# Leaves and partial products of a triangular solve in four column groups

## The chip, the cores and the metric

The kernel runs on one core of a Trainium2 chip. The metric is the device time of one execution in microseconds. The engines are TensorE (PE, with its weight loads as PEld), VectorE (DVE), ScalarE (ACT), GpSimd (POOL) and SyncE (SP), which issues transfers. PE writes to PSUM only, 128 partitions wide.

## What is computed

Four layers stand one behind another: a linear attention, a gated feed-forward layer, a second attention and a mixture of experts. The change lies in the second attention, of which this is the core:

```
# 64 heads (4 batches x 16), 1024 rows, head size 16
logits = einsum('bhqd,bhkd->bhqk', q, k) * scale
probs  = softmax(logits + causal_mask, axis=-1)
L      = eye(s) - tril(probs, -1)
rhs    = diagonal(probs)[..., None] * v
A      = solve_triangular(L, rhs, lower=True)
```

All of it is fp32; the logits are made from bf16 parts of q and k. The rows of A are solved in order: row i needs all rows of A before it, weighted by the probabilities of row i.

## The kernel before

**Tiling.** The stage `softmax_and_solve` works in 16 steps, named p: two halves of 32 heads (HEADS2), and in each half 8 blocks of 128 query rows. Within a block the 128 rows are cut into four leaves of 32 rows (LEAF), named q. A step consists of these tasks, each a namedtuple in the list that `solve_plan` makes:

- *measure*: the scores of one head against all keys up to the block, the row maximum on VectorE (L1175), the exponential with its sum on ScalarE (L1297). There are 32 for each block, made two steps ahead.
- *own*: the scores of the block against itself, transposed, for eight heads at a time (L1380, with the causal mask added by L1382), and their exponential into `own_T` (L1315). There are four for each block.
- *past* and *next*: the scores of the block against the keys of earlier blocks (L1392), their exponential (L1321, L1326) and the products with the rows of A already solved (*products*, L1405; *gather*, L1417). The products go to PSUM in four groups of columns of the array: the head's number modulo 4 gives the group (`slot_of`), and the group gives the 32 partitions of PSUM in which the result lands.
- *turn_u*: four by four transposes back (L1425), then the right side of the block is made (L1248).
- *leaves*: VectorE takes the four 32x32 diagonal blocks of each head out of `own_T` (L1211); GpSimd inverts them by 31 steps of elimination (L1161, L1165); *inverse* is VectorE's transpose of the result (L1217).
- *leaf* q: for each of 32 heads one matmul of the 32x32 inverse with the 32x16 right side (L1434), into the same rows of `ps_g` as the right side has; VectorE copies them into A (`keep_rows`, L1261).
- *partial* q: for each head one matmul of the probabilities of the next 32 rows with the rows of A solved in this block so far (L1441, 32, 64 or 96 rows deep), into `ps_g`; VectorE adds them to the right side (`right_side`, L1256).

So each step has the chain leaf 0, partial 0, leaf 1, partial 1, leaf 2, partial 2, leaf 3. A product with the rows of a block needs its last leaf's copy.

**Order.** `solve_plan` lays all tasks in one list; every engine walks the same list in order, and semaphores (`rhs_ready`, `rows_done`, `rows_copied`, `partial_done`) hold the engines together. The tasks of the chain are put at even distances between the tasks that fill the step; the last step has no filling. Scores, the gather and the transposes share three rooms of PSUM (`ps_s`, ROOMS = 3); a room is free once the exponential that reads it is done. So PE can be at most three scores ahead of ScalarE.

Below, a period is the time from one transpose L1217 to the next; it holds the chain of one step and the work that is put between.

Of the kernel before, what the change touches and what calls it, by code (L numbers as in the profile page):

```python
# [11 lines left out]
ALU = mybir.AluOpType  # L12
# [3 lines left out]
P = 128  # L16
# [5 lines left out]
NH, HD = 16, 16  # L22
# [60 lines left out]
def at_least(eng, sem, value):  # L83

    if value > 0:
        eng.wait_ge(sem, value)
# [588 lines left out]
HEADS2 = 2 * NH  # L675
LEAF = 32
# [346 lines left out]
def softmax_and_solve(nc, x_sb, const, parts, a_sb, qk_own, k_all, k_loaded, ones_in):  # L1023
# [3 lines left out]
    NB = TPB  # L1027
    with nc.cleanup_on_exit(), ExitStack() as ctx:
        sb, ps, sem = scope(nc, ctx, "att")
        q_blk = sb("q_blk", [KROWS + 3, 3, HEADS2, P], BF16)  # L1030
# [19 lines left out]
        u_T = sb("u_T", [P, 8, P])  # L1050
        rhs = sb("rhs", [P, HEADS2, HD])
        ps_s = ps("ps_s", [P, ROOMS, SEQ])
        ps_g = ps("ps_g", [P, HEADS2, HD])
        ps_p = ps("ps_p", [P, SLOTS, P])
        names = ("const_ready", "scored", "maxed", "expd", "multiplied", "past_taken", "gathered", "u_added",
                 "u_turned", "logged", "shifted", "shift_turned", "split_step", "parts_ready", "shift_in",
# [5 lines left out]
        KQ = KROWS + 3  # L1062
        STEPS = 2 * (LEAF - 1)
        plan = solve_plan()

        def completed(t):

# [30 lines left out]
        def rows_of(q):  # L1098
            return slice(q * LEAF, (q + 1) * LEAF)

        def a_half(p):
            return a_sb[:, p % NB].rearrange("p (x b) c -> p x (b c)", x=2)[:, p // NB]

        def a_of(p, j, head):
            return a_sb[:, j].rearrange("p b (h d) -> p (b h) d", d=HD)[:, p // NB * HEADS2 + head, :]
# [5 lines left out]
        with nc.Block() as blk:  # L1111
# [59 lines left out]
            def _(dve):  # L1171
# [81 lines left out]
                def right_side(p, q):  # L1253
                    r = rows_of(q)
                    dve.wait_ge(m["partial_done"], p * 3 + q)
                    dve.tensor_tensor(rhs[r], ps_g[r], rhs[r], ALU.add).then_inc(m["rhs_ready"], 1)  # L1256

                def keep_rows(p, q):
                    r = rows_of(q)
                    dve.wait_ge(m["rows_done"], p * 4 + q + 1)  # L1260
                    dve.tensor_copy(a_half(p)[r], ps_g[r].rearrange("p h d -> p (h d)")  # L1261
                                    ).then_inc(m["rows_copied"], 1)

                dve.tensor_copy(eye_b[:], eye).then_inc(m["const_ready"], 1)
                dve.tensor_copy(bias_b[:], const["causal_bias"]).then_inc(m["const_ready"], 1)
# [79 lines left out]
            def _(pe):  # L1345
# [28 lines left out]
                def own(t):  # L1374
                    p, i = t.p, t.p % NB
                    free(t)
                    pe.wait_ge(m["shift_in"], 48 * (p + 1))
                    for h in range(8):
                        out = room(t)[:, h * P:(h + 1) * P]
                        pe.matmul(out, k_all[:, 8 * t.a + h, i * P:(i + 1) * P], q_blk[:, p % 3, 8 * t.a + h, :],  # L1380
                                  start=True, stop=False)
                        mm = pe.matmul(out, bias_b[:], eye_b[:], start=False, stop=True)  # L1382
                    mm.then_inc(m["scored"], 1)

                def scores(t):
# [42 lines left out]
                def solve_leaf(p, q):  # L1428
                    r = rows_of(q)
                    pe.wait_ge(m["inverse_taken"], p + 1)  # L1430
                    pe.wait_ge(m["rhs_ready"], p * 4 + q + 1)
                    at_least(pe, m["rows_copied"], p * 4 + q)
                    for h in range(HEADS2):
                        mm = pe.matmul(ps_g[r, h, :], inverse_T[r, :, h], rhs[r, h, :], start=True, stop=True)  # L1434
                    mm.then_inc(m["rows_done"], 1)

                def partial(p, q):
                    r2 = rows_of(q + 1)
                    pe.wait_ge(m["rows_copied"], p * 4 + q + 1)
                    for h in range(HEADS2):  # L1440
                        mm = pe.matmul(ps_g[r2, h, :], own_T[p % 2][0:(q + 1) * LEAF, h, r2],  # L1441
                                       a_of(p, p % NB, h)[0:(q + 1) * LEAF], start=True, stop=True)
                    mm.then_inc(m["partial_done"], 1)

                pe.wait_ge(m["const_ready"], 4)
# [462 lines left out]
```

## Time and profile before

| | us |
|---|---|
| median of 3 runs | 2958.76 (2957.36 to 2963.85) |
| profiled execution, device time | 2961.01 |
| profiled execution, span | 2959.2 |
| busy: PE / DVE / ACT / POOL | 2449.7 / 1380.7 / 1025.7 / 855.7 |
| leaves, PE (L1434) | 243.9 |
| partial products, PE (L1441) | 158.2 |
| own blocks, PE (L1380 with L1382) | about 95 |

Busy time is the time in which at least one instruction of an engine runs. Matmuls are pipelined: sixteen matmuls of 0.27 us each can be busy for 0.63 us together. A matmul of fp32 shows as two records, so a leaf of 32 matmuls has 64. The granted clock stands as a share of TensorE's full 2.4 GHz; 0.5 is 1.2 GHz.

In a row of the timeline the number in brackets is the idle time of the engine just before, and what ended it.

### The profile page before, as it was taken

The page shows a single profiled execution, that of the slowest core. Times are in us where ns is not written, and L with a number is a line of the kernel's source. Part 1 is how long each engine was busy: PE and PEld are TensorE (multiplying, and loading weights), DVE is VectorE, ACT ScalarE, POOL GpSimd, SP SyncE. Part 2 cuts the span into 40 slices and gives each one's busy share as a digit, 9 for nine tenths or more (in the row PEclk, how much of TensorE's full clock was granted, in tenths as well). Part 3 has the DMA queues.
Part 4 walks back from the last instruction along what each step waited for, and adds up shares of the span by engine and source line. Part 5 has one row for each costly group of instructions (what it writes and reads, how often), then busy time and mean ns, then how long its engine had stood idle before and what let it go on. Part 6 is the DMA issues. An engine that isn't in the chain of part 4 may idle for free. (4 is left out here: it accounts for less than half of the span.)

```text
span 2959.2 us, 51219 instructions
## 1 busy us (share of the span) xinstructions
PE 2449.7 (83%) x20920; PEld 1678.9 (57%) x20920; DVE 1380.7 (47%) x2802; ACT 1025.7 (35%) x1954; POOL 855.7 (29%) x1440
## 2 busy tenths in 40 slices
PE   7988699956554788888887588888888789999996
PEld 4666456533322666566575466655657656666664
DVE  5777533335454445544523554455452524333442
ACT  2222111112134455545643344555553212112110
POOL 2444211124224444441340653334314300000000
PEclk9999899978765555666675556666757789999998
DMA  2000000021761101000053111010000220000001
GB/s 78 1 1 1 33 1 0 0 76 64 122 103 12 13 12 13 2 13 13 8 66 38 12 12 13 12 12 2 2 2 2 63 68 1 1 0 0 0 0 57
DMA packets 92504, 68.59 MB, mean 23 GB/s; under 512 B 56483, under 2 KB 83619, under 8 KB 92163
## 3 DMA queue, kind: packets, MB, share of 16 engines
q1 hardware_dynamic: 88736, 59.08, 10.3%
q10 hardware_dynamic: 3555, 6.49, 1.7%
q8 instruction: 156, 2.56, 0.4%
q14 instruction: 57, 0.47, 0.1%
HBM read 43.99 MB, written 20.97 MB: 22 GB/s over the span
## 5 line engine op out<-in xcount | busy, mean ns | idle before, releaser
L1297 ACT ACTIVATE att_ps_s<-att_ps_s,att_neg_max 128x256 f32<-128x256 f32 (+7 forms) x512 | 364.7, 712 | 355.6 <-DVE att_neg_max L1175 351.9
L1363 PE MATMUL att_ps_s<-k_all,att_q_blk 96*128 96x512 bf16 (+3 forms) x768 | 315.4, 493 | 122.4 <-ACT att_ps_s L1297 98.9
L1175 DVE TENSOR_REDUCE att_neg_max<-att_ps_s 128x1 f32<-128x256 f32 (+7 forms) x512 | 368.0, 754 | 83.3 <-PE att_ps_s L1366 78.3
L1161 POOL TENSOR_TENSOR att_outer<-att_leaf,att_inverse 128x31 f32<-128x31 f32 (+15 forms) x496 | 249.5, 503 | 318.5 <-DVE att_leaf L1211 280.8
L1434 PE MATMUL att_ps_g<-att_rhs,att_inverse_T 32*32 32x16 f32 x4096 | 243.9, 209 | 43.2 <-DVE att_inverse_T L1217 37.8
L1165 POOL TENSOR_TENSOR att_inverse<-att_inverse,att_outer 128x31 f32<-128x31 f32 (+15 forms) x496 | 266.3, 537 | 38.9
L1434 PEld LDWEIGHTS att_ps_g<-att_rhs,att_inverse_T 32*32 32x32 f32 x4096 | 237.2, 145 | 60.1 <-DVE att_inverse_T L1217 40.9
L1811 PE MATMUL moe_ps_y<-moe_w,moe_hT 128*128 128x256 f32 x1152 | 263.8, 382 | 3.1 <-DVE moe_hT L1698 3.1
L1811 PEld LDWEIGHTS moe_ps_y<-moe_w,moe_hT 128*128 128x128 f32 x1152 | 220.4, 192 | 65.2 <-issue 32.5
L1709 DVE SCALAR_TENSOR_TENSOR moe_acc<-moe_ps_y,moe_comb,moe_acc 128x256 f32<-128x256 f32 x256 | 106.2, 477 | 289.7 <-PE moe_ps_y L1811 289.7
L1795 PE MATMUL moe_ps_h<-moe_xT,moe_w 128*128 128x512 f32 x512 | 232.8, 598 | 0.0
L1321 ACT ACTIVATE att_probs<-att_ps_s 128x1024 f32<-128x1024 f32 x168 | 170.9, 1023 | 176.2 <-PE att_ps_p L1405 115.0
L1363 PEld LDWEIGHTS att_ps_s<-k_all,att_q_blk 96*128 96x128 bf16 x768 | 69.7, 116 | 264.0 <-ACT att_ps_s L1297 212.3
L1392 PE MATMUL att_ps_s<-att_q_blk,k_all 99*128 99x128 bf16 x1792 | 180.6, 268 | 17.7 <-DVE att_rhs L1248 11.4
L1753 ACT ACTIVATE moe_hT<-moe_ps_h 128x512 f32<-128x512 f32 x128 | 69.5, 595 | 353.9 <-PE moe_ps_h L1795 288.5
L1405 PE MATMUL att_ps_p<-att_probs,a_sb 128*16 128x128 f32 x2688 | 145.1, 351 | 48.3 <-DVE att_u_T L1225 33.0
L1392 PEld LDWEIGHTS att_ps_s<-att_q_blk,k_all 99*128 99x128 bf16 x1792 | 141.4, 121 | 61.6 <-issue 32.0
L1153 POOL MEMSET att_inverse<- 128x1024 f32 x16 | 15.2, 951 | 517.5 <-DVE att_inverse_T L1217 507.7
L1441 PEld LDWEIGHTS att_ps_g<-a_sb,x_sb 32*32 32x32 f32 (+2 forms) x3072 | 153.1, 144 | 18.1 <-issue 15.0
L1261 DVE COPY a_sb<-att_ps_g 32x512 f32<-32x512 f32 x64 | 44.0, 687 | 252.6 <-PE att_ps_g L1434 252.6
L1441 PE MATMUL att_ps_g<-a_sb,x_sb 32*32 32x16 f32 (+2 forms) x3072 | 158.2, 205 | 2.4 <-DVE a_sb L1261 2.3
L1366 PE MATMUL att_ps_s<-att_bias_b,att_eye_b 128*128 128x128 bf16 x512 | 154.9, 305 | 0.0
(216 smaller groups left out, 3783.4 us busy)
## 6 DMA issues: line engine op xcount, KB each, us to landing
qk_parts<-rot_stage SPq DMA_DIRECT2D x8, 1536.0 KB, 5.9
att_q_blk<-qk_parts SPq DMA_DIRECT2D x192, 64.0 KB, 4.3
k_all<-qk_parts ACTq DMA_DIRECT2D x24, 256.0 KB, 23.6
k_all<-qk_parts SPq DMA_DIRECT2D x24, 256.0 KB, 9.4
x_rest<-x_sb SPq DMA_DIRECT2D x1, 4096.0 KB, 18.3
x_sb<-x_rest SPq DMA_DIRECT2D x8, 512.0 KB, 4.3
moe_w<-in_L_ffn_w SPq DMA_DIRECT2D x16, 256.0 KB, 5.4
out_x<-x_sb SPq DMA_DIRECT2D x4, 1024.0 KB, 8.4
```

What stands on the lines that cost most here:

```text
L1161: pool.tensor_tensor(t, leaf[:, k + 1:LEAF, k].unsqueeze(2).broadcast_to([P, below, w]), inverse[:, k, 0:w].unsqueeze(1).broadcast_to([P, ...
L1165: pool.tensor_tensor(inverse[:, k + 1:LEAF, 0:w], inverse[:, k + 1:LEAF, 0:w], t, ALU.add).then_inc(m["leaf_step"], 1)
L1175: dve.tensor_reduce(neg_max[:, t.p % 2, t.a:t.a + 1], room(t)[:, 0:W], AX, ALU.max, negate=True).then_inc(m["maxed"], 1)
L1297: act.activation(room(t)[:, 0:W], room(t)[:, 0:W], ACT.Exp, bias=neg_max[:, t.p % 2, t.a:t.a + 1], accum_out=total[:, t.p % 2, t.a:t.a + 1 ...
L1321: act.activation(probs[:, PAST[t] % 2], room(t), ACT.Exp).then_inc(m["expd"], 1)
L1363: mm = pe.matmul(room(t)[:, c:c + w], q_blk[0:KROWS, p % 3, n, :], k_all[0:KROWS, n, c:c + w], start=True, stop=not own)
L1366: mm = pe.matmul(room(t)[:, W - P:W], eye_b[:], bias_b[:], start=False, stop=True)
L1392: mm = pe.matmul(room(t)[:, at:at + P], k_all[:, h0 + x, (j0 + y) * P:(j0 + y + 1) * P], q_blk[:, t.p % 3, h0 + x, :], start=True, stop=True)
L1434: mm = pe.matmul(ps_g[r, h, :], inverse_T[r, :, h], rhs[r, h, :], start=True, stop=True)
L1441: mm = pe.matmul(ps_g[r2, h, :], own_T[p % 2][0:(q + 1) * LEAF, h, r2], a_of(p, p % NB, h)[0:(q + 1) * LEAF], start=True, stop=True)
L1795: mm = pe.matmul(ps_h[:, e % 2, k2, :], w, xT[:, b, k, :], start=(k == 0), stop=(k == KC - 1))
L1811: mm = pe.matmul(ps_y[:, i, :], hT[:, e % 2, k, i * P:(i + 1) * P], w_2[:, e, k, :], start=(k == 0), stop=(k == KC - 1))
```

## The change

`ps_g` becomes a tile of four slots by eight heads by 16 columns. Head h has its leaf and its partial in the column group c = h % 4, that is in the c-th 32 partitions of PSUM, whatever the leaf's number q: slot 0 holds the leaves (`leaf_of`), slot 1 the right sides (`side_of`). So 32 matmuls that used one 32x32 place of the array now use four of them in turn.

Since the right side of the rows q+1 lies in other partitions than its partial, TensorE gathers it: ahead of each of the leaves 0 to 2 four matmuls with rows of the identity bring it to `side_of(c)`, and the partial is added to it there (start=False). VectorE then copies where it added. Since the results of four groups lie in four sets of partitions, each copy of VectorE becomes four: 32 partitions by 8 heads by 16 columns.

In the own blocks the matmul that adds the causal mask (L1382) goes. What stood above the diagonal there is not read by any later step.

```diff
@@ -1050,7 +1050,7 @@
         u_T = sb("u_T", [P, 8, P])
         rhs = sb("rhs", [P, HEADS2, HD])
         ps_s = ps("ps_s", [P, ROOMS, SEQ])
-        ps_g = ps("ps_g", [P, HEADS2, HD])
+        ps_g = ps("ps_g", [P, 4, 8, HD])
         ps_p = ps("ps_p", [P, SLOTS, P])
         names = ("const_ready", "scored", "maxed", "expd", "multiplied", "past_taken", "gathered", "u_added",
                  "u_turned", "logged", "shifted", "shift_turned", "split_step", "parts_ready", "shift_in",
@@ -1062,6 +1062,14 @@
         KQ = KROWS + 3
         STEPS = 2 * (LEAF - 1)
         plan = solve_plan()
+
+        def leaf_of(c):
+
+            return ps_g[c * LEAF:(c + 1) * LEAF, 0]
+
+        def side_of(c):
+
+            return ps_g[c * LEAF:(c + 1) * LEAF, 1]
 
         def completed(t):
 
@@ -1253,13 +1261,17 @@
                 def right_side(p, q):
                     r = rows_of(q)
                     dve.wait_ge(m["partial_done"], p * 3 + q)
-                    dve.tensor_tensor(rhs[r], ps_g[r], rhs[r], ALU.add).then_inc(m["rhs_ready"], 1)
+                    for c in range(4):
+                        last = dve.tensor_copy(rhs[r].rearrange("p (g c) d -> p c g d", c=4)[:, c], side_of(c))
+                    last.then_inc(m["rhs_ready"], 1)
 
                 def keep_rows(p, q):
                     r = rows_of(q)
                     dve.wait_ge(m["rows_done"], p * 4 + q + 1)
-                    dve.tensor_copy(a_half(p)[r], ps_g[r].rearrange("p h d -> p (h d)")
-                                    ).then_inc(m["rows_copied"], 1)
+                    for c in range(4):
+                        last = dve.tensor_copy(a_half(p)[r].rearrange("p (g c d) -> p c g d", c=4, d=HD)[:, c],
+                                               leaf_of(c))
+                    last.then_inc(m["rows_copied"], 1)
 
                 dve.tensor_copy(eye_b[:], eye).then_inc(m["const_ready"], 1)
                 dve.tensor_copy(bias_b[:], const["causal_bias"]).then_inc(m["const_ready"], 1)
@@ -1377,9 +1389,8 @@
                     pe.wait_ge(m["shift_in"], 48 * (p + 1))
                     for h in range(8):
                         out = room(t)[:, h * P:(h + 1) * P]
-                        pe.matmul(out, k_all[:, 8 * t.a + h, i * P:(i + 1) * P], q_blk[:, p % 3, 8 * t.a + h, :],
-                                  start=True, stop=False)
-                        mm = pe.matmul(out, bias_b[:], eye_b[:], start=False, stop=True)
+                        mm = pe.matmul(out, k_all[:, 8 * t.a + h, i * P:(i + 1) * P], q_blk[:, p % 3, 8 * t.a + h, :],
+                                       start=True, stop=True)
                     mm.then_inc(m["scored"], 1)
 
                 def scores(t):
@@ -1430,16 +1441,23 @@
                     pe.wait_ge(m["inverse_taken"], p + 1)
                     pe.wait_ge(m["rhs_ready"], p * 4 + q + 1)
                     at_least(pe, m["rows_copied"], p * 4 + q)
+                    if q < 3:
+                        r2 = rows_of(q + 1)
+                        for c in range(4):
+                            pe.matmul(side_of(c), eye[:, r2], rhs[:].rearrange("p (g c) d -> p c g d", c=4)[:, c],
+                                      start=True, stop=False, skip_group_check=True)
                     for h in range(HEADS2):
-                        mm = pe.matmul(ps_g[r, h, :], inverse_T[r, :, h], rhs[r, h, :], start=True, stop=True)
+                        mm = pe.matmul(leaf_of(h % 4)[:, h // 4], inverse_T[r, :, h], rhs[r, h, :], start=(q == 3),
+                                       stop=True, skip_group_check=True)
                     mm.then_inc(m["rows_done"], 1)
 
                 def partial(p, q):
                     r2 = rows_of(q + 1)
                     pe.wait_ge(m["rows_copied"], p * 4 + q + 1)
                     for h in range(HEADS2):
-                        mm = pe.matmul(ps_g[r2, h, :], own_T[p % 2][0:(q + 1) * LEAF, h, r2],
-                                       a_of(p, p % NB, h)[0:(q + 1) * LEAF], start=True, stop=True)
+                        mm = pe.matmul(side_of(h % 4)[:, h // 4], own_T[p % 2][0:(q + 1) * LEAF, h, r2],
+                                       a_of(p, p % NB, h)[0:(q + 1) * LEAF], start=False, stop=True,
+                                       skip_group_check=True)
                     mm.then_inc(m["partial_done"], 1)
 
                 pe.wait_ge(m["const_ready"], 4)
```

The plan, its order and the semaphores stay. The last step, in the row of TensorE, before:

```order
L1405 MATMUL att_ps_p<-att_probs,a_sb 16x128 x8
L1417 MATMUL att_ps_s<-att_p_next,a_sb 16x128 x32
L1425 MATMUL att_ps_s<-const,att_u_T 128x128 x8
L1434 MATMUL att_ps_g<-att_rhs,att_inverse_T 32x16 x32
L1441 MATMUL att_ps_g<-a_sb,x_sb 32x16 x32
L1434 MATMUL att_ps_g<-att_rhs,att_inverse_T 32x16 x32
L1441 MATMUL att_ps_g<-a_sb,x_sb 32x16 x32
```

And the same place after (L1447 is the gathering of the right side, L1450 the leaf, L1458 the partial):

```order
L1416 MATMUL att_ps_p<-att_probs,a_sb 16x128 x8
L1428 MATMUL att_ps_s<-att_p_next,a_sb 16x128 x32
L1436 MATMUL att_ps_s<-const,att_u_T 128x128 x8
L1447 MATMUL att_ps_g<-att_rhs,const 32x128 x4
L1450 MATMUL att_ps_g<-att_rhs,att_inverse_T 32x16 x32
L1458 MATMUL att_ps_g<-a_sb,x_sb 32x16 x32
L1447 MATMUL att_ps_g<-att_rhs,const 32x128 x4
L1450 MATMUL att_ps_g<-att_rhs,att_inverse_T 32x16 x32
L1458 MATMUL att_ps_g<-a_sb,x_sb 32x16 x32
```

The number of matmuls in a leaf and a partial stays; four of 128 columns stand ahead of each leaf but the last, and nothing else moved. In VectorE's row, in a stretch of measures, before:

```order
L1175 TENSOR_REDUCE att_neg_max<-att_ps_s 128x1 x3
L1261 COPY a_sb<-att_ps_g 32x512
L1175 TENSOR_REDUCE att_neg_max<-att_ps_s 128x1 x9
L1256 TENSOR_TENSOR att_rhs<-att_ps_g,att_rhs 32x512
L1175 TENSOR_REDUCE att_neg_max<-att_ps_s 128x1 x8
```

And after:

```order
L1183 TENSOR_REDUCE att_neg_max<-att_ps_s 128x1 x3
L1272 COPY a_sb<-att_ps_g 32x8x16 x4
L1183 TENSOR_REDUCE att_neg_max<-att_ps_s 128x1 x9
L1265 COPY att_rhs<-att_ps_g 32x8x16 x4
L1183 TENSOR_REDUCE att_neg_max<-att_ps_s 128x1 x8
```

The copies and the adds stand at the same places among the maxima, four instructions for one.

## Rows read from the trace of the kernel before

**Rows 1.** The page, part 1: busy time and share of the span.

```profile
PE 2449.7 (83%) x20920; PEld 1678.9 (57%) x20920; DVE 1380.7 (47%) x2802; ACT 1025.7 (35%) x1954; POOL 855.7 (29%) x1440
```

**Rows 2.** Windows, from one L1217 to the next; the sum is over all sixteen.

```profile
core 0: us, PE busy (x) PEld busy (x) DVE busy (x) ACT busy (x) POOL busy (x), PEclk, DMA share, GB/s
...
1383.50:1489.70 106.20, 95.31 (x1193) 62.75 (x1193) 57.23 (x64) 67.79 (x96) 33.29 (x64) 0.68 0.08 9
...
2210.00:2278.20 68.20, 63.37 (x1120) 51.06 (x1120) 18.04 (x26) 27.20 (x27) 33.31 (x64) 0.80 0.01 2
2278.20:2318.00 39.80, 29.76 (x465) 28.73 (x466) 6.05 (x9) 4.01 (x5) 0.00 (x0) 0.52 0.12 37
sum 1368.80, PE 1150.06 PEld 831.98 DVE 638.52 ACT 687.89 POOL 499.29; mean PE 71.88 PEld 52.00 DVE 39.91 ACT 42.99 POOL 31.21
```

**Rows 3.** Groups by line, 880 to 2320 us: busy us, mean ns | idle before.

```profile
L1434 PE MATMUL att_ps_g<-att_rhs,att_inverse_T 32*32 32x16 f32 x4096 | 243.9, 209 | 43.2 <-DVE att_inverse_T L1217 37.8 <-issue 5.4
...
L1441 PE MATMUL att_ps_g<-a_sb,x_sb 32*32 32x16 f32 (+2 forms) x3072 | 158.2, 205 | 2.4 <-DVE a_sb L1261 2.3
...
L1382 PE MATMUL att_ps_s<-att_eye_b,att_bias_b 128*128 128x128 bf16 x512 | 94.8, 278 | 0.0
...
L1192 DVE CAST att_shift_parts<-att_ps_s 32x128 bf16<-32x128 f32 x16 | 4.5, 278 | 7.8 <-PE att_ps_s L1372 7.8
```

**Rows 4.** Timeline, a leaf and a partial among measures: PE, then ACT, then DVE.

```profile
1441.89 3.81 PE L1434 MATMUL att_ps_g<-att_rhs,att_inverse_T 32*32 32x16 f32 x64
...
1456.37 3.60 PE L1441 MATMUL att_ps_g<-a_sb,x_sb 96*32 96x16 f32 x64
...
1448.08 1.09 ACT L1297 ACTIVATE att_ps_s<-att_ps_s,att_neg_max 128x1024 f32<-128x1024 f32 x1 [3.61 <-DVE att_neg_max L1175]
...
1451.78 1.09 ACT L1297 ACTIVATE att_ps_s<-att_ps_s,att_neg_max 128x1024 f32<-128x1024 f32 x1 [0.23 <-DVE att_neg_max L1175]
...
1445.74 0.69 DVE L1261 COPY a_sb<-att_ps_g 32x512 f32<-32x512 f32 x1 [2.51 <-PE att_ps_g L1434]
1446.82 3.49 DVE L1175 TENSOR_REDUCE att_neg_max<-att_ps_s 128x1 f32<-128x1024 f32 x3 [0.38 <-PE att_ps_s L1366]
```

**Rows 5.** Timeline, past blocks, PE and its weight loads.

```profile
1384.82 3.70 PEld L1434 LDWEIGHTS att_ps_g<-att_rhs,att_inverse_T 32*32 32x32 f32 x64 [0.70 <-DVE att_inverse_T L1217]
1384.82 3.81 PE L1434 MATMUL att_ps_g<-att_rhs,att_inverse_T 32*32 32x16 f32 x64 [0.53 <-DVE att_inverse_T L1217]
...
1388.56 1.03 PE L1392 MATMUL att_ps_s<-att_q_blk,k_all 99*128 99x128 bf16 x8
...
1390.52 1.03 PE L1392 MATMUL att_ps_s<-att_q_blk,k_all 99*128 99x128 bf16 x8
...
1394.53 0.62 PE L1392 MATMUL att_ps_s<-att_q_blk,k_all 99*128 99x128 bf16 x8
...
1400.64 2.19 PE L1441 MATMUL att_ps_g<-a_sb,x_sb 32*32 32x16 f32 x64
```

**Rows 6.** Timeline, PE in the last period and just before it.

```profile
2272.17 3.17 PE L1417 MATMUL att_ps_s<-att_p_next,a_sb 128*16 128x128 f32 x64 [0.32 <-DVE a_sb L1261]
...
2288.48 3.78 PE L1434 MATMUL att_ps_g<-att_rhs,att_inverse_T 32*32 32x16 f32 x64 [0.82 <-issue]
...
2293.03 3.59 PE L1441 MATMUL att_ps_g<-a_sb,x_sb 64*32 64x16 f32 x64 [0.78 <-DVE a_sb L1261]
```

**Rows 7.** Timeline, matmuls of 128 columns in fp32, PE and its loads.

```profile
1395.07 0.35 PEld L1405 LDWEIGHTS att_ps_p<-att_probs,a_sb 128*16 128x16 f32 x16
1395.08 0.63 PE L1405 MATMUL att_ps_p<-att_probs,a_sb 128*16 128x128 f32 x16
...
1730.94 1.94 PE L1417 MATMUL att_ps_s<-att_p_next,a_sb 128*16 128x128 f32 x64
...
1734.21 1.04 PE L1425 MATMUL att_ps_s<-const,att_u_T 128*128 128x128 f32 x8
```

**Rows 8.** Timeline, ScalarE in a run of own blocks.

```profile
1655.71 1.02 ACT L1315 ACTIVATE x_sb<-att_ps_s 128x1024 f32<-128x1024 f32 x1 [0.68 <-PE att_ps_s L1382]
```

**Rows 9.** Timeline, the inverse of block 8 on GpSimd and VectorE.

```profile
1631.70 0.25 POOL L1161 TENSOR_TENSOR att_outer<-att_leaf,att_inverse 128x31 f32<-128x31 f32 x1 [54.46 <-DVE att_leaf L1211]
...
1669.23 1.25 DVE L1217 STREAM_TRANSPOSE att_inverse_T<-att_inverse 128x1024 f32<-128x1024 f32 x1 [9.16 <-POOL att_inverse L1165]
```

## The prediction

> **What bounds the kernel now.** I read the page's busy times first [rows 1]: TensorE is busy 83% of the span, VectorE as the next 47%. The windows cut the stage that the change touches at the sixteen transposes L1217, one for each block of 128 query rows (a period) [rows 2]. The reader is to see two things. The sixteen periods take 1368.8 us. TensorE is busy 1150 of them, ScalarE 688, VectorE 639, GpSimd 499; in the largest periods (106 us) it is 95 against 68 and 57. The granted clock is 0.52 to 0.80 of full speed. So TensorE's order of work sets the time, and what it waits for is small beside it. Which lines fill it, the groups by line tell [rows 3]: the leaves (L1434) 243.9 us and the partial products (L1441) 158.2 us, 402 us for matrices of 32 rows; the own blocks (L1380, L1382) 95 us, in turns of one matmul each.
>
> Then the timeline, to see what 1 us of TensorE is worth. In the measure stretches TensorE scores a head, VectorE takes the maximum, ScalarE the exponential, in three rooms; a leaf in between stops all of it. Around the leaf of 3.81 us at 1441.89, ScalarE sits idle 3.61 us where it otherwise idles 0.23, and the partial of 3.60 us stands between the same kind of turns [rows 4]. So there nearly the whole of a leaf or a partial is time lost. In the stretches of past blocks TensorE runs without a gap [rows 5]. In the last period nothing else is left, and leaf, copy, partial, add stand one behind another [rows 6]. Everywhere a leaf or a partial counts almost in full.
>
> **Leaves.** Each is 64 records (two for each of the 32 matmuls), all in one 32x32 corner of the array. (3.81 - 0.21) / 63 = 57 ns from one to the next, at either clock: the leaves in [rows 5] and in [rows 6] both take 3.8 us. The change spreads the heads over four column groups. What four groups do is seen in L1405: 128 columns of fp32 take (1.04 - 0.28) / 7 = 109 ns a record on the whole array (L1425), and (0.63 - 0.28) / 15 = 23 ns in four column groups [rows 7], so they run four at a time. Best: 57 / 4 = 14.3 ns, a leaf of 0.90 + 0.21 = 1.11 us. The fastest pace that a row shows over a long group is L1417, (1.94 - 0.29) / 63 = 26 ns [rows 7], a leaf of 1.86 us; worst is no overlap at all, 3.81. I take 1.11, because 26 ns is what 128 streamed columns need (109 / 4) and a leaf has 16. Saved: 64 x 2.70 = 173 us.
>
> The trace also shows that weights are loaded while another group computes: in [rows 7] 16 loads of about 0.1 us start inside 0.35 us, under matmuls of nearly 0.3 us that use the same 128 rows. The Trainium skill (TensorE: Matmul & The Clock Gate, Part 3, The mechanism, on what overlaps) says that a weight load overlaps matmuls in flight only when the row group differs; within a leaf it is the same. By that rule the leaf would keep its 3.81 us and this term would be nought; the row speaks against it, for 128-row tiles.
>
> **Partials.** At the low clock 3.60 us, (3.60 - 0.21) / 63 = 54 ns a record; at the high one 2.19 us, 32 ns [rows 4, 5]. By four: 0.85 + 0.21 = 1.06 and 0.50 + 0.2 = 0.7. From the sum of 158.2 us about 38 of the 48 are slow ones. Saved: 38 x 2.54 + 10 x 1.49 = 111 us. With 26 ns each would take 1.86: 38 x 1.74 + 10 x 0.33 = 69 us.
>
> **Four matmuls more ahead of three leaves in four** (identity by right side, 128 columns, four column groups, 8 records). The nearest row is L1405: 16 records take 0.63 us fast [rows 7], and slow the 128 columns take twice 109 ns, by four 55 a record. 8 records add 0.19 to 0.44 us; a turn from 128 rows to 32 in the array may add a little. I take 0.35 x 48 = 17 us of cost, all on the path, since it stands between the right side and the leaf.
>
> **VectorE's copies.** Each `keep_rows` and each add was one instruction of 32x512, 0.69 us [rows 4]. Now four of 32x128. Nearest: one cast of 32x128 from PSUM, 0.278 us (L1192) [rows 3], four of them 1.11; if an instruction cost nothing of itself, four quarters would take 0.69 again. I take 1.05, near the row: +0.35 on each of 112. Behind them in VectorE's row stand the next maxima, and TensorE's next leaf or partial. With 1024 keys VectorE idles 0.38 us after the copy [rows 4], so there it is hidden; with few keys, and in the last period, it isn't. I charge 96 of them in full, not the 16 last copies of a block: 34 us.
>
> **Own blocks.** 512 bf16 matmuls go. From one exponential to the next it is 0.68 + 1.02 = 1.70 us, where ScalarE waits for TensorE's sixteen matmuls [rows 8]; with eight TensorE needs half, but ScalarE 1.02, so ScalarE becomes the bound there. Half of the 95 us, 47, would go from TensorE; I count 24 of it, bounds 10 and 47.
>
> **What isn't gained.** Between the leaf transposes of block 8 and its inverse, GpSimd needs 37.5 us (1631.70 to 1669.2), and VectorE's transpose and the leaf behind it wait for its end [rows 9]: one leaf and one partial in it bring nothing, 4 us. The shortest periods (68 us) [rows 2], which come out near 52, still hold those 37.5 and what goes before them, and may lose 1 or 2 us each. The clock: where the own blocks now wait for ScalarE, TensorE may stay at the low clock (1.2 GHz) over the gather; L1417 takes 1.94 us fast and 3.17 slow [rows 6, 7], about 1.2 x 14 = 17 us. Against it stands that after a short leaf the clock may not fall: the group L1392 behind a leaf takes 1.03 us instead of 0.62 [rows 5]. I take 10 us of loss.
>
> **Sum.** 173 + 111 + 24 - 17 - 34 - 4 - 10 = 243 us. The profiled execution took 2961.0 us (2959.2 its span), 2.2 above the median of the three runs; 2958.8 - 243 = about 2715 us.
>
> **Rival 1, the pace of issue (0.24).** The records of a leaf don't come closer than 26 ns, whatever the groups do, since no long group in the trace does. Then 125 + 69 + 24 - 17 - 34 - 3 - 10 = 154 us, 2805 us. For it: that is the fastest steady pace seen. Against it: within [rows 7] it is explained by the columns alone. The Trainium skill (TensorE: Matmul & The Clock Gate, Part 1, Wait — 56ns, not 53.3ns?) gives about 25 ns as the least distance between two matmuls however small; by that figure a leaf would be near 1.8 us, the same case.
>
> **Rival 2, slower than before (0.09).** The loads of 32 columns into one row group run one after another, as they do now (64 loads in 3.70 us [rows 5]). Then leaves and partials keep their time, and the change pays 17 + 34 for 24 in the own blocks: 27 us more, 2986 us. It decides at the leaf: if four groups bring it down by less than 0.5 us, the additions win. Against it: the overlapping loads of [rows 7]. The rule of the Trainium skill named under the leaves would lead here.
>
> **Rival 3, something else takes over (0.09).** TensorE, with less to do, is granted the low clock in the stretches of past blocks too: a pair of L1392 and L1405 takes 1.96 us from start to start slow (1388.56 to 1390.52) [rows 5] and 1.1 fast (1394.53 on) [rows 5, 7]. Over some 60 pairs that gives back 50 us: 2765 us. For it: the granted clock is 0.52 in the last period, where TensorE waits most, and 0.80 in the one before [rows 2].
>
> **Chances and range.** Forecast 0.58, rivals 0.24, 0.09, 0.09. The forecast's own bounds: hidden copies and the whole of the own blocks give 243 + 34 + 23 = 300 (2659); 20 ns a record instead of 14 and 0.7 us for the four added matmuls give about 180 (2780). The range 2665 to 2805 takes in rival 3 and reaches to rival 1. Faster by over 0.2% (6 us, what a measurement of this kernel can tell) 0.90, within it 0.02, slower 0.08.
>
> **What would show it.** A leaf should be a group of 64 records in about 1.1 us, with the added four about 1.5; a partial 0.7 to 1.1; the four copies 1.0 to 1.1; the largest periods about 90 us instead of 106, the short ones 52; ScalarE's idle time around a leaf down from 3.6 us to about 1.9. It is wrong if the 64 records take over 1.7 us (rival 1), if they take 3.8 (rival 2), or if they are short and the periods aren't: then see the granted clock and what TensorE waits for.

## The result, and the profile after

| | before | after | ratio |
|---|---|---|---|
| median, us | 2958.06 (2957.14 to 2963.85) | 2736.84 (2733.03 to 2744.71) | 0.9252 [0.9227, 0.9276] |
| profiled execution, span | 2959.2 | 2742.9 | |
| mean granted clock | 0.778 | 0.797 | |

The change takes 221 us away; forecast were 243 (2715 us), and the time lies inside the range 2665 to 2805. The page of the changed kernel, part 1, against [rows 1]:

```profile
PE 2157.5 (79%) x20792; PEld 1376.4 (50%) x20792; DVE 1435.0 (52%) x3138; ACT 1023.4 (37%) x1954; POOL 857.9 (31%) x1440
```

TensorE is busy 292 us less, VectorE 54 us more; ScalarE and GpSimd do what they did. The groups by line of the stage (880 to 2130 us) say where, against [rows 3]. L1450 is the leaf, L1458 the partial, L1447 the gathering of the right side, L1272 the copy behind a leaf, L1225 the transpose of the inverse:

```profile
L1450 PE MATMUL att_ps_g<-att_rhs,att_inverse_T 32*32 32x16 f32 x4096 | 98.9, 236 | 1.4 <-issue 1.4
L1458 PE MATMUL att_ps_g<-a_sb,x_sb 32*32 32x16 f32 (+2 forms) x3072 | 47.5, 207 | 3.9 <-DVE a_sb L1272 3.9
L1447 PE MATMUL att_ps_g<-att_rhs,const 128*32 128x128 f32 x384 | 26.6, 361 | 45.9 <-DVE att_inverse_T L1225 43.2 <-issue 2.7
L1272 DVE COPY a_sb<-att_ps_g 32x128 f32<-32x128 f32 x256 | 73.4, 287 | 138.8 <-PE att_ps_g L1450 136.1
L1225 DVE STREAM_TRANSPOSE att_inverse_T<-att_inverse 128x1024 f32<-128x1024 f32 x16 | 19.8, 1236 | 29.5 <-POOL att_inverse L1173 29.5
```

The mean of one record moved little (209 to 236 ns, 205 to 207), but the time in which at least one of them runs fell by 145 us for the leaves and 111 us for the partials, so several run at a time. The copy behind a leaf takes 73.4 / 64 = 1.15 us instead of 0.69.

The same leaf and partial as in [rows 4], in the same stretch of measures; TensorE, then ScalarE, then VectorE:

```profile
1362.82 0.66 PE L1447 MATMUL att_ps_g<-att_rhs,const 128*32 128x128 f32 x8
1363.41 1.52 PE L1450 MATMUL att_ps_g<-att_rhs,att_inverse_T 32*32 32x16 f32 x64
...
1375.78 1.06 PE L1458 MATMUL att_ps_g<-a_sb,x_sb 96*32 96x16 f32 x64
...
1367.49 1.09 ACT L1309 ACTIVATE att_ps_s<-att_ps_s,att_neg_max 128x1024 f32<-128x1024 f32 x1 [2.09 <-DVE att_neg_max L1183]
...
1365.01 1.19 DVE L1272 COPY a_sb<-att_ps_g 32x128 f32<-32x128 f32 x4 [0.85 <-PE att_ps_g L1450]
1366.23 3.49 DVE L1183 TENSOR_REDUCE att_neg_max<-att_ps_s 128x1 f32<-128x1024 f32 x3
```

The partial is at the forecast 1.06 us to the digit. The leaf takes 1.52, not 1.11. Its first record starts 0.59 us after the first of its gather; with the gather, from 1362.82 to 1364.93, it is 2.11 us where one leaf of 3.81 stood. ScalarE's idle time around it went from 3.61 to 2.09 us. VectorE's idle time of 0.38 us between copy and maximum is gone: here the longer copy has used up its cover.

The windows from one transpose to the next, as in [rows 2]: the first is a short period, then the largest, the seventh, a late one and the last:

```profile
950.00:1006.50 56.50, 38.81 (x677) 24.45 (x677) 37.40 (x75) 29.70 (x73) 33.73 (x65) 0.53 0.11 16
...
1309.40:1401.10 91.70, 77.10 (x1185) 43.75 (x1185) 60.25 (x85) 67.61 (x96) 33.32 (x64) 0.70 0.09 11
1401.10:1491.40 90.30, 58.45 (x1156) 41.44 (x1156) 22.48 (x52) 29.37 (x37) 33.32 (x64) 0.66 0.69 81
...
2022.90:2074.20 51.30, 42.72 (x1144) 32.91 (x1144) 21.13 (x46) 27.10 (x27) 33.49 (x64) 0.93 0.01 3
2074.20:2102.00 27.80, 14.03 (x486) 11.86 (x487) 9.30 (x30) 4.01 (x5) 0.00 (x0) 0.52 0.15 47
...
sum 1152.00, PE 861.30 PEld 533.13 DVE 692.40 ACT 686.05 POOL 501.49; mean PE 53.83 PEld 33.32 DVE 43.28 ACT 42.88 POOL 31.34
```

The sixteen periods take 1152.0 us instead of 1368.8. The largest went from 106.20 to 91.70 (forecast about 90), the short ones to 51 to 57 (forecast 52). One period breaks the pattern. The seventh should have shrunk like the largest, which lost 14.5 us, and it grew. Before it read

```profile
1489.70:1574.80 85.10, 68.16 (x1132) 52.85 (x1132) 19.56 (x32) 29.27 (x37) 33.29 (x64) 0.73 0.69 84
```

and now it takes 90.30 us with TensorE busy for only 58 of them. Its share of the DMA engines' time, 0.69, stands out among the others in both. TensorE's timeline there:

```profile
1433.30 0.37 PE L1416 MATMUL att_ps_p<-att_probs,a_sb 128*16 128x128 f32 x1 [5.79 <-issue]
...
1446.02 0.58 PE L1403 MATMUL att_ps_s<-att_q_blk,k_all 99*128 99x128 bf16 x4 [6.07 <-issue]
...
1471.39 0.62 PE L1416 MATMUL att_ps_p<-att_probs,a_sb 128*16 128x128 f32 x6 [7.21 <-issue]
...
1485.16 1.90 PE L1428 MATMUL att_ps_s<-att_p_next,a_sb 128*16 128x128 f32 x30 [7.15 <-issue]
```

Four times TensorE stands for 6 to 7 us with nothing to wait for that the profile shows, in the middle of groups of one line. The kernel before had three such stops in its seventh period:

```profile
1535.43 1.04 PE L1405 MATMUL att_ps_p<-att_probs,a_sb 128*16 128x128 f32 x13 [5.03 <-issue]
...
1559.12 1.88 PE L1434 MATMUL att_ps_g<-att_rhs,att_inverse_T 32*32 32x16 f32 x31 [2.93 <-issue]
...
1572.51 0.69 PE L1425 MATMUL att_ps_s<-const,att_u_T 128*128 128x128 f32 x2 [4.33 <-issue]
```

In the changed kernel's stretch SyncE issues 24 transfers of 256 KB, the keys of the second half of the heads. The first row below is that issue, the second the busy share of the 16 DMA engines from 1400 to 1500 us in 40 slices:

```profile
1416.75 49.86 SPq L697 DMA_DIRECT2D k_all<-qk_parts  x24
```

```profile
DMA  6000000799999999920000699999999999900000
```

Three questions are left: why a leaf is 0.46 us longer than a partial, what the additions (gather, copies) and the mask's matmuls really cost or give, and what happens in the seventh period.

### The profile page after: what moved, and what is told of

Its sections match the earlier page's. It is cut to its first block and busy times, and to the rows that moved or that the text cites. A ratio compares the mean times of both kernels' runs of the same rounds, so it can differ in the third digit from the quotient of the medians.

```text
span 2742.9 us, 51299 instructions
## 1 busy us (share of the span) xinstructions
PE 2157.5 (79%) x20792; PEld 1376.4 (50%) x20792; DVE 1435.0 (52%) x3138; ACT 1023.4 (37%) x1954; POOL 857.9 (31%) x1440
## 5 line engine op out<-in xcount | busy, mean ns | idle before, releaser
L1403 PE MATMUL att_ps_s<-att_q_blk,k_all 99*128 99x128 bf16 x1792 | 173.6, 261 | 31.1 <-DVE att_rhs L1256 11.4
L1416 PE MATMUL att_ps_p<-att_probs,a_sb 128*16 128x128 f32 x2688 | 136.8, 334 | 66.6 <-DVE att_u_T L1233 43.3
L1403 PEld LDWEIGHTS att_ps_s<-att_q_blk,k_all 99*128 99x128 bf16 x1792 | 135.8, 118 | 78.6 <-issue 41.3
L1272 DVE COPY a_sb<-att_ps_g 32x128 f32<-32x128 f32 x256 | 73.4, 287 | 138.8 <-PE att_ps_g L1450 136.1
L1813 PEld LDWEIGHTS moe_ps_h<-moe_xT,moe_w 128*128 128x128 f32 x512 | 97.0, 192 | 96.2 <-issue 93.7
L531 POOL TENSOR_TENSOR moe_ln_out_rstd<-moe_ln_out_var,const 128x4 f32<-128x4 f32 x8 | 8.1, 1008 | 424.1 <-DVE moe_ln_out_var L525 424.1
L1219 DVE STREAM_TRANSPOSE att_leaf<-x_sb 32x1024 f32<-32x1024 f32 x64 | 122.5, 1914 | 0.7
L1416 PEld LDWEIGHTS att_ps_p<-att_probs,a_sb 128*16 128x16 f32 x2688 | 69.9, 110 | 93.0 <-issue 64.7
```

The source lines that it names most:

```text
L1219: last = dve.transpose(leaf[r].rearrange("p i j -> p (i j)"), own_T[p % 2][r, :, r].rearrange("p h i -> p i h"))
L1403: mm = pe.matmul(room(t)[:, at:at + P], k_all[:, h0 + x, (j0 + y) * P:(j0 + y + 1) * P], q_blk[:, t.p % 3, h0 + x, :], start=True, stop=True)
L1416: mm = pe.matmul(slot_of(t.p, h0 + x), a_of(t.p, j0 + y, h0 + x), probs[:, PAST[past] % 2, at:at + P], start=(j0 + y == 0 and (h0 + x) % 8 ...
L1813: mm = pe.matmul(ps_h[:, e % 2, k2, :], w, xT[:, b, k, :], start=(k == 0), stop=(k == KC - 1))
```

## The experiments

All ratios are to the kernel before, timed on the same chip. Where two changed kernels are compared, the difference is that of their ratios times 2960 us; with the intervals as they are it is good to 4 to 9 us, and to 12 us for the mask put back.

**The inverse stored in rows.** A partial takes its weights from `own_T` at 4 bytes' distance, a leaf from `inverse_T[r, :, h]`, every 32nd element (128 bytes' distance). On both kernels the transpose now writes in strides, and the leaf reads in a row:

```diff
-        inverse_T = sb("inverse_T", [P, LEAF, HEADS2])
+        inverse_T = sb("inverse_T", [P, HEADS2, LEAF])
-                    dve.transpose(inverse_T[:].rearrange("p i h -> p (i h)"), ...
+                    dve.transpose(inverse_T[:].rearrange("p h i -> p i h"), ...
-                        mm = pe.matmul(..., inverse_T[r, :, h], rhs[r, h, :], ...
+                        mm = pe.matmul(..., inverse_T[r, h, :], rhs[r, h, :], ...
```

> The changed kernel with the inverses stored head by head, so that the 32 columns of weights that a leaf loads lie side by side and not 128 bytes apart; VectorE's transpose L1225 writes in strides instead (longer, some 0.7 us by the strided leaf transposes, 1.91 us for 32x1024 against 1.23 for 128x1024). The leaves took 1.55 us in the changed kernel, 21 ns a record and uneven, where I forecast 1.11; the partials, whose weights lie side by side, took 1.06 and 0.73 as forecast. Theory A: the strided reads of the weights are what one column group needed 57 ns for and what four groups now share; side by side the leaf takes 1.05 us slow and 0.73 fast like a partial, 64 x 0.5 to 0.8 us less on TensorE, some 30 us, less 0.7 to 2 us on VectorE sixteen times: 2705 to 2725 us. Rival: the leaf is held by something else (the right side's reads, PSUM): 1.55 us as before, 2737 to 2755 us.

> The kernel before with the inverses stored head by head (VectorE's transpose writes in strides), nothing else. In the changed kernel this took the leaf from 1.55 to 1.05 or 0.73 us. Theory A: the strided weights were the leaf's bound before as well; the leaf comes from 3.81 us down to what a partial takes, 3.60 at the low clock and 2.19 at the high one: 40 leaves x 0.2 and 24 x 1.6 would be 46 us of TensorE, less VectorE's longer transpose (16 x 0.7): 2925 us. Rival: in one column group the strides are hidden and only four groups at once show them: 2959 to 2970 us.

On the changed kernel: 2717.81 us, 0.9178 [0.9160, 0.9196], 22 us less than the changed kernel. Its groups by line:

```profile
L1450 PE MATMUL att_ps_g<-att_rhs,att_inverse_T 32*32 32x16 f32 x4096 | 60.6, 200 | 1.4 <-issue 1.4
...
L1225 DVE STREAM_TRANSPOSE att_inverse_T<-att_inverse 128x1024 f32<-128x1024 f32 x16 | 30.7, 1920 | 29.5 <-POOL att_inverse L1173 29.5
```

The leaves fall by 38 us, and the sixteen transposes give 11 of it back on VectorE. A leaf now has the length of a partial, at the low clock and at the high one:

```profile
1355.30 1.05 PE L1450 MATMUL att_ps_g<-att_rhs,att_inverse_T 32*32 32x16 f32 x64
...
1411.15 0.73 PE L1450 MATMUL att_ps_g<-att_rhs,att_inverse_T 32*32 32x16 f32 x64
```

On the kernel before: 2918.72 us, 0.9861 [0.9841, 0.9881], 41 us less:

```profile
L1434 PE MATMUL att_ps_g<-att_rhs,att_inverse_T 32*32 32x16 f32 x4096 | 196.2, 198 | 55.2 <-DVE att_inverse_T L1217 49.5 <-issue 5.7
```

The first row is a leaf of the kernel before while the granted clock is 1.00, the others are leaves with the inverse in rows, at the high and at the low clock:

```profile
1411.60 3.80 PE L1434 MATMUL att_ps_g<-att_rhs,att_inverse_T 32*32 32x16 f32 x64
```

```profile
1396.08 2.19 PE L1434 MATMUL att_ps_g<-att_rhs,att_inverse_T 32*32 32x16 f32 x64
...
1423.97 3.59 PE L1434 MATMUL att_ps_g<-att_rhs,att_inverse_T 32*32 32x16 f32 x64
```

So the 57 ns a record of the old leaf, the same at either clock, were the strided weights, and in rows it behaves as a partial does. The prediction divided 57 by four and came to the partial's pace; the strided leaf in four groups runs at (1.52 - 0.21) / 63 = 21 ns a record instead.

**The mask's matmuls.** Put back into the changed kernel, and taken out of the kernel before:

```diff
-                        mm = pe.matmul(out, k_all[...], q_blk[...], start=True, stop=True)
+                        pe.matmul(out, k_all[...], q_blk[...], start=True, stop=False)
+                        mm = pe.matmul(out, bias_b[:], eye_b[:], start=False, stop=True)
```

> The changed kernel with the mask's matmul put back into the own blocks, nothing else. It isolates the 512 matmuls whose part in the profiles is 97.6 us of TensorE before against 47.8 after. Theory A (my prediction's): ScalarE becomes the bound in the own blocks, so only about 24 of the 50 us are on the path: 2737 + 24 = 2761 us. Rival: TensorE sets the time there as well, nearly all of it counts: 2737 + 45 = 2782 us or more, since the low clock behind it comes back too. If neither: under 10 us, 2745, the own blocks lie beside other work.

> The kernel before with the mask's matmuls left out of the own blocks, the change's last part alone (what they mask is read nowhere, so the result stays). Put back into the changed kernel they cost 0.0104 of 2958 us, 31 us. Theory A: the own blocks' part is independent of the rest: 2958 - 31 = 2927 us. Rival: before, TensorE is the bound more often, so it is worth more, 40 us or more (2918 us); or, with ScalarE as the bound in the run of own blocks either way, less, 24 us as I had forecast (2934 us).

Put back: 2764.64 us, 0.9356 [0.9323, 0.9389]; without them the changed kernel is 31 us shorter. Taken out of the kernel before, which then doesn't mask what no later step reads: 2950.8 us, 0.9964 [0.9951, 0.9977], only 11 us, less than either expectation, at a granted clock of 0.769 against 0.778. Behind the own blocks stand the gather of the past and its transposes. First the kernel before, then the one without the mask, at the same place of the same step:

```profile
1272.51 1.95 PE L1417 MATMUL att_ps_s<-att_p_next,a_sb 128*16 128x128 f32 x64
...
1275.78 1.04 PE L1425 MATMUL att_ps_s<-const,att_u_T 128*128 128x128 f32 x8
```

```profile
1260.89 3.17 PE L1416 MATMUL att_ps_s<-att_p_next,a_sb 128*16 128x128 f32 x64
...
1264.90 1.24 PE L1424 MATMUL att_ps_s<-const,att_u_T 128*128 128x128 f32 x8
```

TensorE, no longer busy all through the own blocks, comes to the gather at the low clock. Over the stage the gather is busy 42.6 us instead of 30.1 (896 records of 370 ns instead of 292), 12.5 us given back in this line alone. Four more lines lengthen, by 16 us together: the partials from 158.2 to 164.3, the scores of past blocks from 180.6 to 185.6, their products from 145.1 to 147.8, the transposes from 15.5 to 17.9. The own blocks fall from about 95 us busy to 56.5, by 38; 38 - 12.5 - 16 leaves 10 of them, near the measured 11. In the changed kernel the gather is busy 35.3, and 30.3 with the mask put back: the loss is there too, but 5 us, and the partials and the scores of past blocks are as long as with the mask.

**One instruction into four on VectorE.** On the kernel before, the same 512 columns in four pieces of 128:

```diff
-                    dve.tensor_tensor(rhs[r], ps_g[r], rhs[r], ALU.add).then_inc(m["rhs_ready"], 1)
+                    for c in range(4):
+                        s = slice(8 * c, 8 * c + 8)
+                        last = dve.tensor_tensor(rhs[r, s], ps_g[r, s], rhs[r, s], ALU.add)
+                    last.then_inc(m["rhs_ready"], 1)
```

and `keep_rows` alike.

> The kernel before, in which each of VectorE's 112 copies and adds of 32x512 is cut into four of 32x128, in the same place; nothing of TensorE is changed. It measures the price of the change's copies by itself: in the changed kernel four took 1.19 us against 0.69 for one, +0.50. Theory A (as my prediction charged it): nearly all of it is on the path, 96 x 0.5 = 48 us: 3006 us. Rival: TensorE's other work and the three rooms hide most of it, and only the last period and the measures of few keys pay: under 20 us, 2960 to 2980 us.

2975.04 us, 1.0050 [1.0036, 1.0064]: 15 us more.

```profile
L1265 DVE COPY a_sb<-att_ps_g 32x128 f32<-32x128 f32 x256 | 57.4, 279 | 250.9 <-PE att_ps_g L1439 250.9
...
L1258 DVE TENSOR_TENSOR att_rhs<-att_ps_g,att_rhs 32x128 f32<-32x128 f32 x192 | 43.5, 282 | 144.3 <-PE att_ps_g L1446 144.3
```

Four take 57.4 / 64 = 0.90 us here instead of 0.69, 24 us over the 112, and 15 of these, 64%, reach the end. In the changed kernel, where the four read four sets of partitions and write heads that lie four apart, they take 1.15, 0.46 us more than one. Which of the two makes 1.15 of 0.90 no run separates. By the same share, which is an assumption, 0.46 x 112 x 0.64 = 33 us.

**The gather of the right side twice.** The four matmuls L1447 are issued twice, `for c in list(range(4)) * 2`; the second four write the same values again.

> The changed kernel with each of the four matmuls that gather the right side issued twice (the second overwrites the first, the result is the same). In the changed kernel the four take 0.66 us at the low clock and 0.43 at the high one to their last end, and the leaf starts some 0.60 or 0.40 us after them, where I had charged 0.35. A second set should add what it streams, 0.43 or 0.21 us, 48 times. Theory A: it stands between the right side and the leaf and counts in full, 48 x 0.35 = 17 us: 2754 us, and the first set costs about 25. Rival: VectorE and the rooms hide it, as they hid a third of the cut copies: under 8 us, 2745 us.

2755.6 us, 0.9309 [0.9296, 0.9322]: 17 us more. Busy time of L1447 goes from 26.6 to 42.4 us, and at the low clock eight records more take 0.42 us (1.08 against 0.66), as the record count of the prediction said:

```profile
1362.03 1.08 PE L1447 MATMUL att_ps_g<-att_rhs,const 128*32 128x128 f32 x16
```

The first eight cost more than the second: they put off the leaf's first record by 0.59 us at the low clock and 0.34 at the high one (1421.15 to 1421.49). With 38 slow and 10 fast ones, as the prediction counted the partials, that is about 25 us, an estimate; measured are the 17 of the second set.

**The keys' load made small.** In the second half only 64 of 1024 columns of each key row are loaded, so all scores of that half are computed on partly old keys and the output isn't the reference's; everything else is done as before. On both kernels:

```diff
+    w = 64 if half else SEQ
...
-        eng.dma_start(k_all[n * HD:(n + 1) * HD, 8 * c:8 * c + 8, :],
-                      src[...][:, c % 2 * 8:c % 2 * 8 + 8]).then_inc(loaded, 16)
+        eng.dma_start(k_all[n * HD:(n + 1) * HD, 8 * c:8 * c + 8, 0:w],
+                      src[...][:, c % 2 * 8:c % 2 * 8 + 8, 0:w]).then_inc(loaded, 16)
```

> The changed kernel, in which the keys of the second half are loaded only in part (64 of 1024 columns; the scores of the second half use the first half's keys in the rest, so its output is not the reference's). In the changed kernel the seventh period took 90.3 us instead of 85.1 and TensorE stood still there four times for 5.8 to 7.2 us in the middle of a group of matmuls, 26 us, without waiting for a semaphore, while all 16 DMA engines were busy with the keys; before it was three times, 12 us. Theory A: TensorE's own instructions come by the same DMA engines and wait behind the keys; without the keys these stops go, 26 us: 2711 us. Rival: the stops have another cause (the queue of TensorE, or the waits hide them): 2730 us or more, and the stops are still there.

> The kernel before with the same part of the keys' load left out as in the run on the changed kernel (its output is not the reference's either). Theory A: its three stops of 2.9 to 5.0 us go too, 12 us: 2946 us. Then the change alone is worth 2946 - 2711 = 235 us and the keys' load takes 14 of it back. Rival: both kernels gain the same, and the load has no part in the difference.

The changed kernel: 2704.05 us, 0.9131 [0.9113, 0.9148], 36 us less. The kernel before: 2942.84 us, 0.9942 [0.9924, 0.9959], 17 us less. The windows of the seventh period, first of the changed kernel with the small load, then of the kernel before with it:

```profile
1396.10:1449.20 53.10, 46.35 (x1156) 34.89 (x1156) 22.44 (x52) 29.11 (x37) 33.53 (x64) 0.87 0.11 19
```

```profile
1487.30:1557.30 70.00, 64.92 (x1132) 51.52 (x1132) 19.35 (x32) 29.21 (x37) 33.33 (x64) 0.80 0.17 20
```

All four stops of the changed kernel are gone and the three of the kernel before, and the clock is 0.87 instead of 0.66 and 0.80 instead of 0.73. With the load out of the way the change takes 17 us from this period (70.0 to 53.1), somewhat more than the 14.5 of the largest, and 240 us from the whole kernel. With the load it takes 19 us less than that: the same transfer costs 17 us before and 36 after. The difference of 19 is good to 10 us.

**The load paced.** Each transfer of the second half waits for the one before it.

```diff
+        if half:
+            eng.wait_ge(loaded, 16 * (NSLOT + n + 1))
```

> The changed kernel, in which SyncE waits for each of the 24 loads of the second half's keys before it issues the next, so that one of 256 KB is under way and not six. The stops of TensorE in the seventh period (26 us in four stops of 5.8 to 7.2 us) went with the keys' load. Theory A: TensorE's instructions wait behind all the transfers that are queued; with one in flight a stop is at most some 2 to 3 us, and half of the stops or more goes, while the keys still come in time: 2737 - 15 = 2722 us. Rival: what counts is the share of the DMA engines' time, not the depth of the queue, or the keys come too late for block 8 now (24 x 4 us = 96 us): 2737 us or more.

2762.23 us, 0.9334 [0.9321, 0.9347]: slower than the changed kernel by 24 us. The stops are gone, and the seventh period takes 56.4 us instead of 90.3. But the load is issued over 107.6 us instead of 49.9, and the scores that need the new keys wait for them in the eighth period, which takes 142.4 us instead of 85.0 (waits of TensorE: us in total, times, longest):

```profile
PE att_ps_s L1377 <- DMA k_all<-qk_parts: 58.7, 3, 24.7
```

With the inverse in rows too:

> The changed kernel with both: inverses stored head by head, and one load of keys in flight. If both gains are real and lie in different places (leaves everywhere, stops in the seventh period), they add: 2718 - 15 = 2703 us. If the faster leaf brings TensorE more into the stops, or the paced load is late, it is no better than the first alone, 2718 us.

2744.37 us, 0.9273 [0.9259, 0.9287]: what the layout gives, pacing takes.

**Two transfers in flight, and the inverse in rows.** The odd and the even transfers of a group have a semaphore each, and a transfer waits only for the last but one:

```diff
-                      ...).then_inc(loaded, 16)
+                      ...).then_inc(loaded[n % 2], 16)
+        if half and n:
+            eng.wait_ge(loaded[1 - n % 2], 16 * (NSLOT // 2 + (n + 1) // 2))
```

> The changed kernel with the inverses stored head by head (2718 us alone) and with two loads of the second half's keys in flight at a time, where one took away all stops of TensorE but made it wait 80 us for keys and queries, which came in 108 us and not 50. Theory A: two in flight keep the DMA engines nearly as busy (50 to 60 us) and a stop of TensorE is only as long as what two transfers have before it: stops of 2 to 4 us, 10 to 15 us less in all: 2705 us. Rival: as soon as the engines are full TensorE's instructions wait as long as before, or the keys come later: 2718 us or more.

2699.2 us, 0.9111 [0.9099, 0.9123]: the fastest of all, 42 us below the changed kernel and 20 below the one with the inverse in rows alone, in whose seventh period TensorE still stops four times for 6.3 to 7.4 us. SyncE's row and the seventh period:

```profile
1409.43 57.86 SPq L697 DMA_DIRECT2D k_all<-qk_parts  x24
```

```profile
1393.40:1447.30 53.90, 43.63 (x1156) 32.04 (x1156) 23.19 (x53) 29.00 (x37) 33.41 (x64) 0.87 0.45 76
```

The load is issued over 58 us instead of 50, the DMA engines' share in the period is 0.45 instead of 0.69, and the period is as short as without a load. No idle time put down to issue is longer than 1.4 us in it and behind it. What is left is a wait of TensorE for the keys in the eighth period, which takes 95 us here against 84 with the inverse in rows alone:

```profile
PE att_ps_s L1378 <- DMA k_all<-qk_parts: 11.2, 2, 9.7
```

## Why the prediction was right, and where it missed

**The bound and the worth of a microsecond.** That TensorE's row sets the time, and that a leaf or partial counts nearly in full, held: TensorE's leaves and partials lost 256 us of busy time. What they gave in time can be read only as the rest: 221 in all, minus 31 of the mask, plus 33 (copies, estimated), 25 (gather, estimated) and 19 (keys' load) makes 267. Forecast were 173 + 111 - 4 = 280. Since 31 is good to 12 us, 19 to 10, and 33 and 25 are estimates, 267 does not differ from 256. It is no measurement of its own.

**Four column groups at a time.** Right, and with it the choice against rivals 1 and 2. The partials take 1.06 us; in rows, the leaves do too: (1.05 - 0.21) / 63 = 13.3 ns a record, half of the 26 ns that rival 1 took as the floor, and at the high clock (0.73 - 0.21) / 63 = 8.3 ns. The Trainium skill (TensorE: Matmul & The Clock Gate, Part 1, Wait — 56ns, not 53.3ns?) gives about 25 ns as the least distance between two matmuls. Counted by record neither number agrees with it; counted by matmul, of two records each, they are 26.7 and 16.5 ns, and the one at the high clock still lies below. The measurement decides. Rival 2 fell by the partials: all four groups of a partial use the same rows of the array, and it went from 3.60 to 1.06 us. The Trainium skill's rule that a weight load overlaps matmuls in flight only where the row group differs (TensorE: Matmul & The Clock Gate, Part 3, The mechanism) would have kept it at 3.60; here too the measurement decides.

**The leaf's size.** This step missed: the leaf was forecast at 1.11 us and takes 1.52 to 1.57 at the low clock, and 1.56 at the high one (the leaf at 1421.49). The working took 57 ns a record as time that four groups share out, without asking why a leaf takes the same at either clock when a partial doesn't. The difference was in the trace: 54 ns slow and 32 fast for the partial, 57 and 57 for the leaf. The two leaves that the prediction names for "either clock" both ran at the low one (granted clock 0.55 and 0.50); that it holds at the high clock as well, the leaf of 3.80 us at 1411.60 shows. Strided weights make the difference, on the kernel before and after. In busy time the leaves gave 145 us instead of 173.

**The gather of the right side.** Mis-sized: 17 us were charged, about 25 is the estimate. At the low clock its eight records take 0.66 us, not 0.19 to 0.44 as bounded; the end of a group (0.21 to 0.28 us for the last record to run through) was left out, and only part of it lies under the leaf. The price of a further record was right.

**VectorE's copies.** 34 us charged, 33 estimated now. That they agree is luck: four take 1.15 to 1.20 us, not 1.05, and by the split copies 64% of the addition reaches the end, not six sevenths; the two errors cancel.

**Own blocks and clock.** 24 - 10 = 14 us net were forecast, 31 (good to 12) are measured. ScalarE's turns do stand one behind another in the changed kernel, three in 3.05 us:

```profile
1394.85 3.05 ACT L1327 ACTIVATE x_sb<-att_ps_s 128x1024 f32<-128x1024 f32 x3 [1.87 <-PE att_ps_s L1392]
```

The named loss at the gather exists, but is 5 us here, and 12.5 in the kernel before. So the same removal is worth 31 us in one kernel and 11 in the other. Why the clock holds better at the gather in the changed kernel no run shows.

**The keys' load.** The miss in kind, not in size: no term and no rival had it. It takes 19 us, where 22 lie between forecast and result. The row was in the trace, the seventh period's DMA share of 0.69 and its three stops put down to issue, but the period was taken as one among sixteen. The total of its stops grew from 12 to 26 us. A likely reason is that a faster TensorE gets through more instructions while the load lasts; why the stops are more and longer no run shows.

**Rival 3.** The loss by the clock in the past blocks didn't come. Their scores and products, 180.6 and 145.1 us busy before, are in the changed kernel's groups by line

```profile
L1403 PE MATMUL att_ps_s<-att_q_blk,k_all 99*128 99x128 bf16 x1792 | 173.6, 261 | 31.1 <-DVE att_rhs L1256 11.4 <-ACT att_p_next L1338 9.3 <-issue 6.1
...
L1416 PE MATMUL att_ps_p<-att_probs,a_sb 128*16 128x128 f32 x2688 | 136.8, 334 | 66.6 <-DVE att_u_T L1233 43.3 <-issue 13.0 <-ACT att_probs L1333 10.3
```

shorter both, and the late period of [rows 2] at a granted clock of 0.80 now has 0.93.

**The sum.** From forecast to result: leaves and partials 13 us less (267 for 280), own blocks with the clock 17 more, copies 1 more, gather 8 less, keys' load 19 less: 22 less together, 243 to 221. It closes because the 267 is the rest of it; taken from measurements are the terms of the own blocks and of the keys' load. That the total came within 22 us is in part luck: the own blocks gave 17 more than forecast and hid most of what the load took.

## What to carry to other kernels

Many small matmuls in one corner of the array can be dealt out over the four column groups, and run four at a time; count what that adds elsewhere (a copy for each set of partitions, a gather where operand and result part), which here took back about a fifth by the estimates above. Before dividing a duration by the number of groups, ask whether it moves with the clock: one that doesn't is a cost of another kind, here the stride of the weights. And look at the period with a saturated DMA share by itself: the same transfer cost the slower kernel 17 us and the faster one 36, and letting two transfers fly instead of all was worth as much as the weights' layout.

## What the runs showed that wasn't expected

- **Strided weights.** fp32 weights of 32 columns at 128 bytes' distance cost 57 ns a record at either clock, against 54 slow and 32 fast in a row; in four groups 21 at either, against 13 and 8.
- **TensorE stops behind full DMA engines.** While the 16 DMA engines are busy to nine tenths, TensorE stops at places where it waits for no one, for 3 to 5 us in the kernel before and 6 to 7 in the changed one (the second of these stops ends about 1 us after the share has fallen). With the transfer made small, or with one or two in flight at a time, they are gone but for 1.4 us at most. That they are fetches of its instructions, which the page of the profile lists among what the DMA engines carry (queue 8, instruction, 155 packets in the span), is an inference; no record of a fetch was tied to a stop.
- **Taking matmuls away can lengthen others.** Without the mask's 512 matmuls, the gather of the kernel before takes up to 3.5 us where it took 1.94 (1717.63 and 1730.94), four other lines lengthen too, and the granted clock of the whole kernel is 0.769 instead of 0.778.
- **Small copies out of PSUM.** Four copies of 32x128 take 0.90 us from one set of partitions into places in a row, and 1.15 to 1.20 from four sets into places with gaps, against 0.69 for one of 32x512.
